# A transformer layer on eight cores: Silu through tanh in the attention stage, down's weights loaded one by one, a fourth attention output buffer, squares on VectorE

## What was changed

- The 20 gate and up steps of the attention stage use ScalarE's Tanh, and VectorE makes (tanh(g/2) + 1) * g and then that times up with the factor 0.5/127; the gate's PSUM bank comes free after VectorE's first step. Later steps keep Silu.
- Down's weights are loaded one at each gate and up step from the place of the old burst on; the gate load stands first at such a step.
- Attention's output has four buffers in place of three, and the reciprocal and `scale` events come later.
- The squares of Q and K run on VectorE and not on Pool, and they are spread differently; the second normalization's apply step (`yn`) goes from ScalarE to VectorE; the order of `t2`, `yn` and the loads of x in the last block is changed.
- In the prologue two loads of Q and K weights and the second half of V's weights are issued later, and V's second rows come before Q and K of the second pair.

```diff
     yield ("xn", 5)
+    yield ("wl", 1)
     yield ("st", 6)
...
     yield ("st", 7)
+    yield ("wl", 2)
+    yield ("wv",)
     yield ("t1", 5)
     yield ("xn", 7)
-    yield from qk(0, 1)
-    yield from sq[2:4]
     yield ("t1", 6)
     yield ("t1", 7)
     for j in range(4, 8):
         yield from v(0, j)
     yield from qk(1, 0)
+    yield from qk(0, 1)
+    yield from sq[2:4]
...
-            add(i // 2 * (n // 2) // 4, e)
-        add(n * 5 // 8, *norms(*nxt))
-        add(n * 7 // 8, ("bnd",) + nxt)
+            add(5 * i * n // 64, e)
+        add(5 * n // 8, norms(*nxt)[0])
+        add(5 * n // 8 + 1, *norms(*nxt)[1:])
+        add(5 * n // 8 + 3, ("bnd",) + nxt)
...
+        if 4 <= j <= 15:
+            add(first, ("t2", j - 4))
+        if 3 <= j <= 14:
+            add(end - 1 if j < 12 else first, ("yn", j - 3), ("x2l", j + 1))
...
-        if 3 <= j <= 14:
-            add(end, ("yn", j - 3))
-            add(end, ("x2l", j + 1))
-        if 4 <= j <= 15:
-            add(end, ("t2", j - 4))
...
-INV_STEPS = (2, 3, 3, 3)
-SCALE_STEPS = (5, 7, 7, 7)
+INV_STEPS = (3, 4, 4, 4)
+SCALE_STEPS = (7, 9, 9, 9)
...
-        o = 1024 * (g % 3) + 512 * i
+        o = 1024 * (g % 4) + 512 * i
         return s_oab[:, o:o + 512]
...
-                    bank_free[bk_] = (m_si, k + 1)
+                    bank_free[bk_] = (m_ga, k + 1) if k < 2 * EARLY else (m_si, k + 1)
...
-                if g >= 3:
-                    act.wait_ge(m_den[g % 3], 32 * (g // 3))
-                    act.wait_ge(m_on, 2 * (g - 2))
+                if g >= 4:
+                    act.wait_ge(m_den[g % 4], 32 * (g // 4))
+                    act.wait_ge(m_on, 2 * (g - 3))
                 act.copy(oab(g, 1), bank(5)).then_inc(m_ob, 1)
...
-                act.activation(yn_at(j), x2_at(j), AF.Identity, bias=lncell(j, 10),
-                               scale=lncell(j, 9)).then_inc(m_yn, 1)
...
+                if k < 2 * EARLY:
+                    if k == 0:
+                        act.wait_ge(m_np, 4 * NB)
+                    act.activation(s_th[:, 512 * (k % 2):512 * (k % 2 + 1)], bank(BANK["gu", k, 0]), AF.Tanh,
+                                   bias=0.0, scale=0.5 / 127.0).then_inc(m_si, 1)
+                    continue
                 act.activation(s_stg[:, 512 * (k % 2):512 * (k % 2 + 1)], bank(BANK["gu", k, 0]), AF.Silu,
                                bias=0.0, scale=1.0 / 127.0).then_inc(m_si, 1)
...
+                v.tensor_tensor(s_q2[:, o:o + 512], src, src, ALU.mult).then_inc(m_sq, 1)
...
+                v.tensor_scalar(yn_at(j), x2_at(j), lncell(j, 9), lncell(j, 10), ALU.mult,
+                                ALU.add).then_inc(m_yn, 1)
+            elif ev[0] == "gu" and ev[2] == 4 and ev[1] < 2 * EARLY:
+                k = ev[1]
+                th = s_th[:, 512 * (k % 2):512 * (k % 2 + 1)]
+                v.wait_ge(m_si, k + 1)
+                v.scalar_tensor_tensor(th, th, 1.0, bank(BANK["gu", k, 0]), ALU.add,
+                                       ALU.mult).then_inc(m_ga, 1)
...
+                    v.scalar_tensor_tensor(s_h[hc][:, 512 * si:512 * (si + 1)], th, 0.5 / 127.0,
+                                           bank(BANK["gu", k, 1]), ALU.mult, ALU.mult).then_inc(m_h, 1)
...
         wv_load(0)
         wqk_load(0)
-        wqk_load(1)
-        wqk_load(2)
-        wv_load(1)
...
-                g.tensor_mul(s_q2[:, o:o + 512], src, src).then_inc(m_sq, 1)
+            elif ev[0] == "wl":
+                wqk_load(ev[1])
+            elif ev[0] == "wv":
+                wv_load(1)
...
                 g.wait_ge(m_x1, NJ)
-                for _ in range(16):
-                    wd_load()
+                n["room"] = 16
             elif ev[0] == "gu" and ev[2] == 7:
...
                 if k + 1 == FIRST_TWO:
                     g.wait_ge(m_up, k + 1)
-                    for _ in range(8):
-                        wd_load()
+                    n["room"] = NHC
+                if n["wd"] < n["room"]:
+                    wd_load()
```

More of the change, by code:

```diff
@@ L225, in fill_of @@
     for j in range(16):
-        at = len(units)
+        first = len(units)
         if j < 12:
@@ L247, in fill_of @@
     for i, e in enumerate(squares(3, 1)):
-        add(i // 2, e)
-    add(5, *norms(3, 1))
-    add(7, ("bnd", 3, 1))
+        add(i, e)
+    add(8, *norms(3, 1))
+    add(10, ("bnd", 3, 1))
     return beside(units, side)
@@ L414, in build_program @@
     top = base
-    for name, size in (("q", 32768), ("k", 32768), ("v", 33280), ("p", 12288), ("oab", 12288), ("r", 4096),
+    for name, size in (("q", 32768), ("k", 32768), ("v", 33280), ("p", 12288), ("oab", 16384), ("r", 4096),
                        ("wv", 16384), ("xt", 16384), ("wqk", 12288), ("xn", 4096), ("xs", 16384),
@@ L428, in build_program @@
     s_p = sbuf("s_p", 6144, BF16, "p")
-    s_oab = sbuf("s_oab", 3072, F32, "oab")
+    s_oab = sbuf("s_oab", 4096, F32, "oab")
     s_r = sbuf("s_r", 1024, F32, "r")
@@ L449, in build_program @@
     s_bo = sbuf("s_bo", 1024, F32, "bv")
+    s_th = sbuf("s_th", 1024, F32, "q2")
     s_h = [sbuf("s_h%d" % i, 2048, BF16, w, off) for i, (w, off) in enumerate(
         [e for c in range(ND) for e in (("k", 4096 * c), ("v", 4160 * c))]
-        + [("p", 4096 * i) for i in range(7)] + [("q2", 0)])]
+        + [("p", 4096 * i) for i in range(8)])]
     s_wdt = [sbuf("s_wd%d" % i, 1024, BF16, w, off) for i, (w, off) in enumerate(
@@ L502, in build_program @@
     m_wd = sem("wd_in")
-    m_den = [sem("den_stored%d" % i) for i in range(3)]
+    m_den = [sem("den_stored%d" % i) for i in range(4)]
     m_dt = [sem("den_spread%d" % i) for i in range(2)]
@@ L550, in build_program @@
     m_si = sem("silu_out")
+    m_ga = sem("gate_out")
     m_h = sem("h_out")
@@ L938, in dve_prog @@
                                 ALU.add).then_inc(m_ve, 1)
+            elif ev[0] == "sqr":
+                b, quad, w, i = ev[1:]
+                c = 4 * quad + i
+                v.wait_ge(m_qe, QK_NO[w, b, c])
+                last = 2 * b + quad - 1
+                if i == 0 and last >= 0:
+                    v.wait_ge(m_np, NRM_NO[last // 2, last % 2, w])
+                src = q_at(b, c) if w == "q" else k_at(c, 512 * b, 512)
+                o = 2048 * (w == "k") + 512 * i
+                v.tensor_tensor(s_q2[:, o:o + 512], src, src, ALU.mult).then_inc(m_sq, 1)
             elif ev[0] == "nrm":
@@ L958, in dve_prog @@
                 v.wait_ge(m_av, G_LAST[g] + 1)
-                if g >= 3:
-                    v.wait_ge(m_den[g % 3], 32 * (g // 3))
-                    v.wait_ge(m_on, 2 * (g - 2))
+                if g >= 4:
+                    v.wait_ge(m_den[g % 4], 32 * (g // 4))
+                    v.wait_ge(m_on, 2 * (g - 3))
                 v.tensor_copy(oab(g, 0), bank(4)).then_inc(m_oa, 1)
@@ L1000, in dve_prog @@
                                        ALU.add).then_inc(m_x1, 1)
+            elif ev[0] == "yn":
+                j = ev[1]
+                v.wait_ge(m_rb, j + 1)
+                if j >= 2:
+                    v.wait_ge(m_yt, j - 1)
+                v.tensor_scalar(yn_at(j), x2_at(j), lncell(j, 9), lncell(j, 10), ALU.mult,
[6 more added lines that the diff above has]
+                                       ALU.mult).then_inc(m_ga, 1)
             elif ev[0] == "gu" and ev[2] == 7:
@@ L1011, in dve_prog @@
                     v.wait_ge(m_on, 2 * NG)
+                if k < 2 * EARLY:
+                    th = s_th[:, 512 * (k % 2):512 * (k % 2 + 1)]
+                    v.wait_ge(m_ga, k + 1)
+                    v.scalar_tensor_tensor(s_h[hc][:, 512 * si:512 * (si + 1)], th, 0.5 / 127.0,
+                                           bank(BANK["gu", k, 1]), ALU.mult, ALU.mult).then_inc(m_h, 1)
+                    continue
                 v.tensor_tensor(s_h[hc][:, 512 * si:512 * (si + 1)], s_stg[:, 512 * (k % 2):512 * (k % 2 + 1)],
@@ L1024, in pool_prog @@
     def pool_prog(g):
-        n = {"st": 0, "wd": 0}
+        n = {"st": 0, "wd": 0, "room": 0}
         def step(i):
@@ L1164, in sp_prog @@
         for j in range(8):
-            if j == 4:
+            if j == 3:
                 sp.wait_ge(m_wv[0], 16)
             x_load(j)
-            if j == 3:
+            if j == 2:
                 sp.dma_start(s_bv[:], dBv).then_inc(m_bv, 16)
@@ L1173, in spread @@
             sp.wait_ge(m_oa, g + 1)
-            sp.dma_start(dDen[g, 0:1, :], oab(g, 0)[64:65, :]).then_inc(m_den[g % 3], 16)
+            sp.dma_start(dDen[g, 0:1, :], oab(g, 0)[64:65, :]).then_inc(m_den[g % 4], 16)
             sp.wait_ge(m_ob, g + 1)
-            sp.dma_start(dDen[g, 1:2, :], oab(g, 1)[63:64, :]).then_inc(m_den[g % 3], 16)
-            sp.wait_ge(m_den[g % 3], 32 * (g // 3 + 1))
+            sp.dma_start(dDen[g, 1:2, :], oab(g, 1)[63:64, :]).then_inc(m_den[g % 4], 16)
+            sp.wait_ge(m_den[g % 4], 32 * (g // 4 + 1))
             if g >= 2:
```

## The computation

```python
x = x + _layernorm(attn(_layernorm(x)))            # 16 heads of 64, causal, S = 2048, D = 1024
x = x + _layernorm(ffn(_layernorm(x)))             # hidden width 3072, integer weights / 127
...
scores = jnp.einsum('bhqd,bhkd->bhqk', q, k) / jnp.sqrt(jnp.float32(HEAD_DIM))
scores = jnp.where(causal[None, None], scores, jnp.float32(-jnp.inf))
attn = jax.nn.softmax(scores, axis=-1)
out = jnp.einsum('bhqk,bhkd->bhqd', attn, v)
...
gate = jnp.einsum('bsd,hd->bsh', x, wg)
up = jnp.einsum('bsd,hd->bsh', x, wu)
h = jax.nn.silu(gate) * up
return jnp.einsum('bsh,dh->bsd', h, wd)
```

## Baseline

| | |
|---|---|
| time, median of 3 runs (lowest to highest) | 1220.51 us (1132.01 to 1234.45) |
| the profiled execution's own time | 1128.81 us |
| its span, slowest core | 1127.3 us (cores 1119.4 to 1127.3) |
| TensorE matmuls busy | 988.0 us, 88% |
| VectorE busy | 409.8 us, 36% |
| ScalarE busy | 525.2 us, 47% |
| Pool busy | 222.0 us, 20% |
| squares on Pool (line 1081), 64 of 128x512 | 1044 and 1104 ns each |
| masks on VectorE (line 917), 128 of 128x256 | 437 ns each |
| second normalization on ScalarE (line 864), in the last block | 1246 ns each |
| gate times up on VectorE (line 1012), 96 of 128x512 | 688 ns each |

### One profiled run, no edit

How to read it: one execution, slowest core, us unless ns; L and a number is a source line. 1 busy time by engine, 2 the same in 40 slices (tenths; PEclk the granted TensorE clock), 3 DMA queues, 4 the chain that set the end, 5 groups by cost and what they waited for, 6 DMA issues and landing times.

```text
span 1127.3 us, 16597 instructions; the slowest of 8 cores (1119.4 to 1127.3 us)
## 1 busy us (share of the span) xinstructions
PE 988.0 (88%) x4936; PEld 421.8 (37%) x4936; DVE 409.8 (36%) x721; ACT 525.2 (47%) x602; POOL 222.0 (20%) x433
## 2 busy tenths in 40 slices
PE   2799678887979989978888899679999999999995
PEld 1344333332323333433333344234444444444442
DVE  2444866656453366631211144111111121222222
ACT  2302447775877759999998825111111111101110
POOL 2322614223030055530000005200000200111110
PEclk9899889998999999999999999979999999999998
DMA  8733333333141625653222202962222740133231
GB/s 191 187 58 56 63 100 67 63 65 94 39 76 40 106 93 154 184 149 77 39 47 48 40 19 81 200 108 41 39 38 38 131 75 1 57 112 112 83 106 56
DMA packets 39923, 93.88 MB, mean 83 GB/s; under 512 B 13280, under 2 KB 13408, under 8 KB 39584
## 3 DMA queue, kind: packets, MB, share of 16 engines
q0 software_dynamic: 15440, 49.29, 24.4%
q1 hardware_dynamic: 23968, 43.40, 11.8%
q10 hardware_dynamic: 432, 0.14, 0.1%
HBM read 116.66 MB, written 17.04 MB: 119 GB/s over the span
## 4 chain that ended last, share of the span: by engine, by line
PE 68%; ACT 10%; DMA 9%; issue 6%; DVE 4%; POOL 1%; SPq 0%; DVEq 0%; ACTq 0%; POOLq 0%
PE ps L781 25%; PE ps L802 15%; PE ps L680 8%; PE ps L693 8%; ACT s_p L826 5%; PE ps L662 5%; PE ps L706 4%; PE ps L757 3%; DMA s_gu<-wgu 2%; DMA s_xs<-x 2%; ACT L826 2%; DMA s_small<-den 2%; DMA s_wv<-wv 1%; DVE s_q L977 1%; DMA den<-s_oab 1%
## 5 line engine op out<-in xcount | busy, mean ns | idle before, releaser
L781 PE MATMUL ps<-s_q,s_gu 128*128 128x512 bf16 x1536 | 346.4, 384 | 21.6 <-DMA s_gu<-wgu 18.4
L826 ACT ACTIVATE s_p<-ps,s_small 128x1024 bf16<-128x1024 f32 (+1 forms) x320 | 297.0, 989 | 144.9 <-PE ps L662 142.1
L781 PEld LDWEIGHTS ps<-s_q,s_gu 128*128 128x128 bf16 x1536 | 150.9, 99 | 205.6 <-issue 32.9
L1012 DVE TENSOR_TENSOR s_h<-s_stg,ps 128x512 bf16<-128x512 bf16 x96 | 66.0, 688 | 330.3 <-PE ps L781 305.4
L680 PE MATMUL ps<-s_p,s_v 128*128 128x512 bf16 (+3 forms) x640 | 148.2, 355 | 27.9 <-DVE s_oab L962 19.4
L802 PE MATMUL ps<-s_wd,s_h 128*128 128x512 bf16 x768 | 165.9, 379 | 0.0
L877 ACT ACTIVATE s_stg<-ps 128x512 bf16<-128x512 f32 x96 | 57.4, 597 | 228.8 <-PE ps L781 228.5
L693 PE MATMUL ps<-s_xt,s_wqk 128*128 128x512 bf16 x512 | 126.2, 388 | 3.8 <-DVE s_small L944 2.8
L662 PE MATMUL ps<-s_q,s_k 64*128 64x512 bf16 (+3 forms) x640 | 98.2, 353 | 32.7 <-ACT s_p L826 31.5
L802 PEld LDWEIGHTS ps<-s_wd,s_h 128*128 128x128 bf16 x768 | 75.1, 98 | 90.6
L680 PEld LDWEIGHTS ps<-s_p,s_v 128*128 128x128 bf16 x640 | 51.2, 98 | 106.0 <-issue 75.2
(11 more groups left out here) (62 smaller groups left out, 666.6 us busy)
## 6 DMA issues: line engine op xcount, KB each, us to landing
s_gu<-wgu POOLq DMA_DIRECT2D x34, 512.0 KB, 5.1
s_wqk<-wqk POOLq DMA_DIRECT2D x24, 512.0 KB, 6.0
s_x<-x SPq DMA_DIRECT2D x20, 512.0 KB, 4.6
s_r<-inv SPq DMA_DIRECT2D x64, 128.0 KB, 2.9
s_x<-x POOLq DMA_DIRECT2D x16, 512.0 KB, 4.7
x<-s_x SPq DMA_DIRECT2D x16, 512.0 KB, 2.9
y<-s_x SPq DMA_DIRECT2D x16, 512.0 KB, 2.9
s_xs<-x SPq DMA_DIRECT2D x12, 512.0 KB, 5.6
```

Source lines behind the costliest of these rows:

```text
L781: m = pe.matmul(bank(bk_), gu_at(ld, w, kc), q_at(si, kc), start=(kc == 0), stop=(kc == ND - 1))
L826: act.activation(dst, src, AF.Exp, bias=nB[:, ND * b + c:ND * b + c + 1], scale=QSCALE).then_inc(m_ex, 1)
L1012: v.tensor_tensor(s_h[hc][:, 512 * si:512 * (si + 1)], s_stg[:, 512 * (k % 2):512 * (k % 2 + 1)], bank(BANK["gu", k, 1]), ALU.mult).then_i ...
```

## Forecast, written ahead of the run

The prediction took TensorE to bound the kernel, standing still for four reasons. Its terms, 20 + 18 + 12 + 6 - 4 = 52 us off 1128.8 us, gave 1077 us, between 1050 and 1105 us.

## Timing with the edit

Faster: a run takes 6.9% less time than it did.

| | before | changed |
|---|---|---|
| time, median (lowest to highest), 4 runs each | 1182.08 us (1132.01 to 1234.45) | 1056.56 us (1054.23 to 1067.99) |
| the profiled execution's own time | 1128.81 us | 1056.29 us |
| ratio, 95% interval | | 0.9306 (0.9166 to 0.9445) |

Some executions, of the kernel before above all, had one die at a lower clock than the other, and ratios and the ranges of the experiments leave those out. In two later sets of runs the kernel before took 1129.7 and 1131.8 us (medians of 7), so about 73 us is the figure to explain.

What follows compares the result with a forecast made beforehand.

Steps and rivals of the forecast that it cites:

- the table loads: Last attention block, ScalarE full: 41 table loads, 52.6 us together, come from alternating exponential and Silu; 18 us gained.
- the squares: 64 squares, 16 normalizations, 20 gate products, about 65 us, go to VectorE; masks and copies may queue; 4 us charged.
- the start: At the start, 4 MB of weights no longer compete with x's rows; 6 of 29.5 us of waiting gained.
- Down's weights: Before a gate and up matmul: one load per step removes the 18.4 us wait and about 1.5 us half-speed; 20 us.
- The fourth buffer: Fourth output buffer removes most of the 19.4 us in which the next group waits for the PSUM copy; 12 us.

## Afterwards

### Why the prediction was right, and where its terms were off

The direction and the range held: the time fell from 1128.8 to 1056.3 us in the profiled executions, where 1077 us was forecast. But the sum of the terms was 52 us and the measured gain 72.6: the gain from the table loads was counted at half its size, the squares had the wrong sign, and the start gave nothing. Three parts tried by themselves make up nearly all of it: Tanh took 33 us off the kernel before, the moved squares 17 us, and loading down's weights in bursts again added 19 us to the changed kernel, 69 of some 73 us. (Such effects need not add up; the sum only shows that little is left for the rest.)

**The main cause: table loads between exponential and Silu.** In attention's last block ScalarE, not TensorE, set the pace (TensorE's score matmuls waited 25.1 us there for the exponentials), and 40 table loads of 1.283 us, 51 us together, stood between exponentials and Silu. With Silu made from Tanh they are gone, and the block fell from 254.1 to 219.7 us, 34 of the 73 us. Two runs show that the loads alone did it: the changed kernel with nothing but ScalarE's function set to Silu (that kernel computes another h and counts for its time alone) took 1088.8 us, 32 more, with the block at 251.6 us; the kernel before with only Tanh and its two products brought in took 1096.9 to 1100.4 us, 33 less, with the block at 219.5 us. So the normalization's move to VectorE and the new order of events were not needed for this gain. ScalarE's own rows show how a load sits in the way (start us, us, engine, line, what); the kernel before:

```profile
536.61 1.28 ACT L877 ACT_TABLE_LOAD   x1
537.91 0.60 ACT L877 ACTIVATE s_stg<-ps 128x512 bf16<-128x512 f32 x1
538.52 1.28 ACT L826 ACT_TABLE_LOAD   x1
539.82 4.13 ACT L826 ACTIVATE s_p<-ps,s_small 128x1024 bf16<-128x1024 f32 x4
```

The changed kernel, where ScalarE now waits for TensorE (in brackets the idle time before, and its releaser):

```profile
507.98 0.60 ACT L878 ACTIVATE s_th<-ps 128x512 f32<-128x512 f32 x1 [1.22 <-PE ps L786]
508.47 2.11 ACT L831 ACTIVATE s_p<-ps,s_small 128x1024 bf16<-128x1024 f32 x2
511.97 2.12 ACT L831 ACTIVATE s_p<-ps,s_small 128x1024 bf16<-128x1024 f32 x2 [1.39 <-PE ps L667]
```

A Silu of 0.60 us cost 3.16 us with the loads on both sides of it. The Trainium skill, on the page "ScalarE: Activation LUTs", section "Table sets: the hidden batching unit", puts tanh into the same table set as exp, and by that rule the loads vanish: the trace agrees, with no load left in the block and the next at 599.54 us, before the first Silu.

The prediction counted 18 us for this term. It had the mechanism and found 25 to 30 us of idle TensorE, but it looked at 160 us of a block of 254 us, and then counted only 18 of them, without a reason. Hardly any other wait stood behind this one: TensorE's idle time in the whole block went from 34.3 to 8.2 us, and its modelled busy time fell by 8.4 us as well.

**Down's weights: right.** The prediction counted 20 us for down's weights loaded one by one and not in a burst ahead of a gate load; it was 20.4: in the changed kernel the stretch between attention and the down projection has 1.3 us of idle TensorE. With the bursts put back alone the kernel took 1075.7 us, 19 more, with one wait of 17.5 us for gate weights. A gate load in that run took 25.8 us from issue to landing (median), in the changed kernel 8.4 us.

**The squares: the wrong sign.** The prediction charged 4 us for bringing some 65 us of work to VectorE, most of it the 64 squares, because masks and copies might queue behind it. What it missed is that the squares on Pool already cost VectorE its time. In the first attention block of the kernel before (start us, us, engine, line, what):

```profile
130.30 8.75 DVE L917 TENSOR_TENSOR s_p<-s_p,s_cst 128x256 bf16<-128x256 bf16 x2
...
130.68 1.05 POOL L1081 TENSOR_TENSOR s_q<-s_q 128x512 bf16<-128x512 bf16 x1
...
137.67 1.03 POOL L1081 TENSOR_TENSOR s_q<-s_k 128x512 bf16<-128x512 bf16 x1
...
139.00 0.80 PE L680 MATMUL ps<-s_p,s_v 128*128 128x256 bf16 x4 [5.75 <-DVE s_p L917]
```

Two masks, 0.48 us when undisturbed, last from 130.30 to 139.05 us, the first of them 8.55 us: it ends when the eighth square in a row on Pool has ended, at 138.70, and TensorE waits 5.75 us for them. For the squares themselves TensorE waited only 1.3 us in this kernel. The page's mean of 437 ns for a mask, which the prediction had before it, hid this: the median is 284 ns and the longest 8553 ns. A scaling, which also reads two tensors in SBUF, took up to 5673 ns, and after the change 702 ns at most. So VectorE gained back most of what it took on: its busy time rose from 409.8 to 421.4 us only, though 26.5 us of squares, 13.0 us of normalization and 13.7 us of extra products came to it. With the squares alone moved in the kernel before, the time fell by 17 us to 1114.9 (10 to 27 by the interval), and no mask of any core took over 0.31 us; with them alone put back in the changed kernel, it took 1073.4 to 1082.9 us, 17 or more above it, of which up to 4.8 us were TensorE's waits for the squares themselves. What the normalization and the extra products cost on VectorE was not tried by itself. The Trainium skill, on the page "SBUF — State Buffer", section "🔬 SBUF: two separate sides", says that an operation of VectorE with two SBUF inputs and one of GpSimd (Pool) that reads SBUF lock a shared pair of ports, that whichever starts first has it for the whole instruction, and that the other is blocked. The trace agrees that VectorE is blocked, but shows it waiting through a row of eight and not for one instruction; and by the rows the mask began 0.38 us before the first of the eight, so they do not show why the mask was the one to be held.

**The fourth buffer: right in kind, credited with too much.** The prediction gave it 12 us of the 19.4 us for which TensorE waited for the copy out of PSUM. That wait was largely the squares' doing: in the first three blocks it was 16.6 to 18.9 us in the eight cores of the kernel before, and with the squares alone moved, the three buffers kept, 11.0 us in the slowest core and 3.7 to 8.2 us in the others. For squares and buffer together 8 us were forecast, and the first three blocks lost 17.7, nearly all by the squares: in the mean of the eight cores the first output projection starts at 393.3 us in the kernel before, at 375.6 with the squares alone moved, and at 374.9 in the changed kernel. Three buffers and the earlier steps put back in the changed kernel cost 5 to 12 us, and 4.4 us in that mean. With the squares put back on Pool in the changed kernel, four buffers, the later steps and the new order together brought that start from 393.3 to 390.7 us only. The fourth buffer by itself was not tried.

**The start: nothing.** 6 us were counted for 4 MB of weights that no longer compete with the rows of x. The first tile did come sooner, with its statistics at 5.82 us against 8.31, but the gain was lost again within the first five tiles: the start is not bound by transfers alone. The fourth tile of x, which the changed kernel holds back until the first half of V's weights has come, reaches VectorE at 23.63 us (23.44 before), and the fifth is held by the order of VectorE's work, here in the changed kernel (start us, us, engine, line, what):

```profile
32.73 0.42 DVE L940 TENSOR_TENSOR s_v<-ps,s_bv 128x256 bf16<-128x256 f32 x1 [5.49 <-PE ps L711]
...
34.80 0.41 DVE L941 TENSOR_TENSOR s_v<-ps,s_bv 128x256 bf16<-128x256 f32 x1
35.13 1.28 DVE L900 BATCH_NORM_STATS2 s_small<-s_xs 128x6 f32<-128x512 f32 x2
```

Its statistics come behind V's copies and start at 35.13 us (33.43 before); VectorE had no wait for a transfer just ahead of them. TensorE's wait for normalized rows stayed at 28.3 us against 29.5. What the best order of the start would give was not tried.

### What to carry to other kernels

Where two functions alternate on ScalarE, count the table loads between them and look whether ScalarE or TensorE is full in that very stretch; a function from the other's table with a product or two on an idle VectorE can be worth most of TensorE's idle time there (26 of 34 us here). Read the longest and the median beside the mean of a group: a mask of 284 ns that sometimes takes 8553 is being blocked, and the timeline shows by whom. A burst of loads that nobody needs yet, in a queue where an urgent load comes next, makes that load late (18.4 us of waiting here); a few at a time behind the urgent load cost nothing that is seen here.

### What the runs showed of the hardware

- Pool's two-input operations on SBUF tensors held up VectorE's operations with two SBUF inputs for the length of a row of them (8.75 us for two masks that take 0.48 us, the first alone 8.55 us, beside eight squares), not for one instruction of 1.04 us. The same square took 1044 to 1104 ns on Pool and 412 to 417 ns on VectorE.
- A table load took 1283 ns and the next function began within 0.02 us of its end (536.61 + 1.28 against 537.91); no further pause is seen in ScalarE's rows.
